# Row normalization of a two-layer graph network: the reciprocal root by one GpSimd power in place of a ScalarE root and a VectorE Newton step

### Which function is being tuned?

```python
def _layernorm(x, axis=-1, eps=1e-05):
    m = jnp.mean(x, axis=axis, keepdims=True)
    v = jnp.var(x, axis=axis, keepdims=True)
    return (x - m) / jnp.sqrt(v + eps)

# x: (16, 512, 128) f32, adj: (512, 512) f32
h = jnp.maximum(_layernorm(x, axis=-1), 0.0)
x = x + L0(h)    # h = h @ fc_in_w.T + b, then 8 Euler steps:
                 # f = sigmoid(alpha) * 0.5 * (adj @ h - h) + h @ (w * d @ w.T) - h + x0; h += f / 8
h = jnp.maximum(_layernorm(x, axis=-1), 0.0)
x = x + L1(h)    # attention over 256 edges, 4 heads, below
return x
```

```python
Xq = (H @ W_lin.T).reshape(bt, n, h, dh); Xv = (H @ W_val.T).reshape(bt, n, h, dh)
e = einsum(leaky_relu(Xq[:, src] + Xq[:, dst], 0.2), a) + log(A0[src, dst] + 1e-8)
attn = softmax of e over the edges that share src
Y = segment_sum(attn * Xv[:, dst], src);  out = Y @ W_out.T
```

### What was edited?

For every set of variances GpSimd raises variance + eps to the power -0.5 in one operation, with the exponents in a constant tile. ScalarE's square roots and VectorE's reciprocal and Newton step (five dependent operations) are gone, and the mean step has one dependent step fewer. The four powers of the setup stand on GpSimd ahead of the two indirect loads of the edge weights; that of a body stands between its normalizations of the third and the fourth batch. Where VectorE called the removed functions it now has a wait on the power in front of the first normalization.

```diff
-        NORM_STEPS = 8
+        NORM_STEPS = 2
@@ gpsimd
+            def rstd(o, var, count, done, cols=slice(0, GB * NT)):
+
+                pool.wait_ge(var, count)
+                pool.tensor_tensor(o, lnw[:, 3, cols], expo[:, 0:cols.stop - cols.start], ALU.pow).then_inc(done, 1)
...
+            def row_rstd(g):
+                rstd(norm2[:, 1, :], S.ln2_var, g + 1, S.ln2_std)
+
+            def end_rstd(h):
+                cols = slice(HALF * h, HALF * h + HALF)
+                rstd(norm2[:, 1, cols], end_var[h], 1, end_std[h], cols)
...
             def end_norm(h, t):
 
                 if t == 2:
-                    pool.wait_ge(end_ln[h], L2)
+                    end_rstd(h)
+                    pool.wait_ge(end_std[h], 1)
...
             def body(g, last):
                 gather_rows(g)
                 x0_norm(g, 2)
+                row_rstd(g - 1)
                 x0_norm(g, 3)
...
+            pool.memset(expo[:, :], -0.5).then_inc(S.iota_done, 1)
+            pool.wait_ge(S.iota_done, 9)
+            for g in range(NG):
+                first_rstd(g)
+            pick_edges()
             pool.wait_ge(S.tb_out, 1)
             add_bias(0)
+            pool.wait_ge(S.ln1_std, NG)
@@ scalar
-            def row_std(g):
-                act.wait_ge(S.ln2_var, g + 1)
-                act.activation(lnw[:, 4, :], lnw[:, 3, :], ACT.Sqrt).then_inc(S.ln2_std, 1)
...
                 blocks(g, 0, 0, 1)
-                row_std(l)
                 blocks(g, 0, 1, 4)
@@ vector
                 dve.wait_ge(step, count + 1)
-                tt(lnw[:, 1, cols], lnw[:, 1, cols], lnw[:, 1, cols], ALU.mult)
+                stt(lnw[:, 1, cols], lnw[:, 1, cols], 0.25, lnw[:, 1, cols], ALU.mult, ALU.mult)
+                ts(lnw[:, 2, cols], lnw[:, 2, cols], 1.0 / D, LN_EPS, ALU.mult, ALU.add)
                 ts(mean_out, lnw[:, 0, cols], 0.5, None, ALU.mult).then_inc(step, 1)
                 dve.wait_ge(step, count + 2)
 
-                stt(lnw[:, 2, cols], lnw[:, 1, cols], D / 4.0, lnw[:, 2, cols], ALU.mult, ALU.add).then_inc(step, 1)
-                dve.wait_ge(step, count + 3)
-                ts(lnw[:, 3, cols], lnw[:, 2, cols], 1.0 / D, LN_EPS, ALU.mult, ALU.add).then_inc(var, 1)
-
-            def norm_rstd(g, count, step, std, rstd_out, cols=slice(0, GB * NT)):
-
-                dve.wait_ge(std, g + 1)
-                dve.reciprocal(lnw[:, 5, cols], lnw[:, 4, cols]).then_inc(step, 1)
-
-                dve.wait_ge(step, count + 4)
-                tt(lnw[:, 0, cols], lnw[:, 5, cols], lnw[:, 5, cols], ALU.mult).then_inc(step, 1)
-                dve.wait_ge(step, count + 5)
-                tt(lnw[:, 0, cols], lnw[:, 0, cols], lnw[:, 3, cols], ALU.mult).then_inc(step, 1)
-                dve.wait_ge(step, count + 6)
-                ts(lnw[:, 0, cols], lnw[:, 0, cols], -0.5, 1.5, ALU.mult, ALU.add).then_inc(step, 1)
-                dve.wait_ge(step, count + 7)
-                tt(rstd_out, lnw[:, 5, cols], lnw[:, 0, cols], ALU.mult).then_inc(step, 1)
-
-                dve.wait_ge(step, count + NORM_STEPS)
+                tt(lnw[:, 3, cols], lnw[:, 1, cols], lnw[:, 2, cols], ALU.add).then_inc(var, 1)
...
             def row_norm(g, i):
 
+                if i == 0:
+                    dve.wait_ge(S.ln2_std, g + 1)
```

More of the change, by code:

```diff
@@ L86, in gnn_two_layers @@
         stats = sb("stats", [P, GB * NT, 6])
-        lnw = sb("lnw", [P, 6, GB * NT])
+        lnw = sb("lnw", [P, 4, GB * NT])
+        expo = sb("expo", [P, GB * NT])
         nodecol = sb("nodecol", [P, NT])
@@ L329, in _, with pick_edges, first_rstd @@
                 pool.tensor_tensor(Ml[:, t, :, :], Mf[:, t, :, :], Mh[:, t, :, :].bitcast(F32), ALU.subtract).then_inc(S.m_lo_first, 1)
[L331 to L335, removed]
+            def pick_edges():
+                pool.wait_ge(S.ed_flat, 1)
+                for t in range(ET):
+                    pool.indirect_dma_start(
+                        picked[:, t:t + 1], None, adj.rearrange("n (m o) -> (n m) o", o=1),
+                        bass.IndirectOffsetOnAxis(ap=flat[:, t:t + 1], axis=0)).then_inc(S.ed_picked, 16)
+            def rstd(o, var, count, done, cols=slice(0, GB * NT)):
+                pool.wait_ge(var, count)
+                pool.tensor_tensor(o, lnw[:, 3, cols], expo[:, 0:cols.stop - cols.start], ALU.pow).then_inc(done, 1)
+            def first_rstd(g):
+                n = GB * NT
+                rstd(rstd1[:, g * n:(g + 1) * n], S.ln1_var, g + 1, S.ln1_std)
+            def row_rstd(g):
[3 more added lines that the diff above has]
+                rstd(norm2[:, 1, cols], end_var[h], 1, end_std[h], cols)
             def add_bias(g):
@@ L879, in end_round @@
                 act.activation(Ch[:, t, half(h)], end_ht(t), ACT.Relu).then_inc(End.h_hi, 1)
-            def end_sqrt(h):
-                act.wait_ge(end_var[h], 1)
-                act.activation(lnw[:, 4, HALF * h:HALF * h + HALF], lnw[:, 3, HALF * h:HALF * h + HALF], ACT.Sqrt).then_inc(end_std[h], 1)
             def end_exponent(h):
@@ L921, in setup @@
                 stack_copy(4)
-                first_std(0)
                 square_copy(2, 1)
@@ L942, in square_copy @@
                 copy((M2h if j == 2 else M3h)[:, c, :], (PL + PA)[c][:, :]).then_inc(S.mt_hi, 1)
-            def first_std(g):
-                act.wait_ge(S.ln1_var, g + 1)
-                act.activation(lnw[:, 4, :], lnw[:, 3, :], ACT.Sqrt).then_inc(S.ln1_std, 1)
             def setup_z():
@@ L983, in first_body @@
                 setup_bias_rows(0)
-                first_std(1)
                 powers(0, 2, 0, 2)
@@ L991, in first_body @@
                 setup_bias_columns(1)
-                first_std(2)
                 powers(0, 3, 0, 2)
@@ L998, in first_body @@
                 blocks(0, 2)
-                first_std(3)
                 blocks(0, 3)
@@ L1051, in _ @@
             l = NG - 1
-            end_sqrt(0)
             for t in range(NT):
@@ L1055, in _ @@
             gather(l, 0, True)
-            end_sqrt(1)
             gather(l, 1, True)
@@ L1132, in first_mean @@
                 dve.wait_ge(S.ln1_done, g + 1)
+                if g:
+                    dve.wait_ge(S.ln1_std, g)
                 n = GB * NT
                 norm_mean(g * NORM_STEPS, S.ln1_step, S.ln1_var, mean1[:, g * n:(g + 1) * n])
-            def first_rstd(g):
-                n = GB * NT
-                norm_rstd(g, g * NORM_STEPS, S.ln1_step, S.ln1_std, rstd1[:, g * n:(g + 1) * n])
             def x0_norm(g, b):
@@ L1143, in x0_norm @@
                     dve.wait_ge(S.x0_lo, n)
+                if b == 0:
+                    dve.wait_ge(S.ln1_std, g + 1)
                 if b == 1 and g:
@@ L1197, in row_mean @@
                 dve.wait_ge(S.ln2_step, g * L2 + NT)
+                dve.wait_ge(S.ln1_std, NG)
                 norm_mean(g * L2 + NT, S.ln2_step, S.ln2_var, norm2[:, 0, :])
-            def row_rstd(g):
-                norm_rstd(g, g * L2 + NT, S.ln2_step, S.ln2_std, norm2[:, 1, :])
             def row_norm(g, i):
+                if i == 0:
+                    dve.wait_ge(S.ln2_std, g + 1)
                 for b in range(GB):
@@ L1295, in end_mean @@
                 norm_mean(NT, end_ln[h], end_var[h], norm2[:, 0, HALF * h:HALF * h + HALF], slice(HALF * h, HALF * h + HALF))
-            def end_rstd(h):
-                norm_rstd(0, NT, end_ln[h], end_std[h], norm2[:, 1, HALF * h:HALF * h + HALF], slice(HALF * h, HALF * h + HALF))
             def end_norm(h, t):
+                if t == 0:
+                    dve.wait_ge(end_std[h], 1)
                 if h:
@@ L1398, in setup @@
                 first_mean(0)
-                first_rstd(0)
                 square_low(2, 1)
@@ L1568, in first_body @@
                 powers(0, 2, 0, 1)
-                first_rstd(1)
                 powers(0, 2, 1, 2)
@@ L1582, in first_body @@
                 powers(0, 3, 0, 1)
-                first_rstd(2)
                 setup_edges_rank(2)
@@ L1595, in first_body @@
                 blocks(0, 3, 0, 1)
-                first_rstd(3)
                 blocks(0, 3, 1, 2)
@@ L1632, in body @@
                 blocks(g, 0, 1, 2)
-                row_rstd(l)
                 row_norm(l, 0)
@@ L1700, in _ @@
             end_first(1, 0)
-            end_rstd(0)
             end_norm(0, 0)
@@ L1714, in _ @@
             gather(l, 0, True)
-            end_rstd(1)
             gather(l, 1, True)
```

### What did one profiled run look like?

The page is one execution under the profiler, slowest core; times in us unless marked ns, Lnnn a source line. Parts: engine busy times, 40 slices in busy tenths (PEclk is TensorE's granted clock), DMA queues, the critical chain, the costliest instruction groups (busy, mean ns, idle before and its releaser), DMA issues.

```text
span 447.4 us, 5894 instructions
## 1 busy us (share of the span) xinstructions
PE 414.6 (93%) x2045; PEld 345.5 (77%) x2045; DVE 294.5 (66%) x837; ACT 146.6 (33%) x343; POOL 67.5 (15%) x72
## 2 busy tenths in 40 slices
PE   2999999999999889999999899999998999997757
PEld 2788867899778777888888778887887798894456
DVE  5879575875944974576458745754487357788783
ACT  2452323232323344423043444230334333413320
POOL 4000000004105101051051010510510005022000
PEclk9999999999999999999999999999999999998856
DMA  7800000000023000000250000002600000000202
GB/s 226 296 2 0 1 1 0 1 0 2 0 85 104 1 1 1 1 0 1 86 196 0 0 0 0 0 1 70 212 0 0 1 0 2 1 1 0 94 1 94
DMA packets 14055, 16.62 MB, mean 37 GB/s; under 512 B 1616, under 2 KB 9168, under 8 KB 14032
## 3 DMA queue, kind: packets, MB, share of 16 engines
q1 hardware_dynamic: 12288, 13.05, 8.7%
q0 software_dynamic: 1024, 3.15, 2.2%
q10 hardware_dynamic: 720, 0.13, 0.2%
HBM read 8.99 MB, written 7.34 MB: 36 GB/s over the span
## 4 chain that ended last, share of the span: by engine, by line
PE 73%; DVE 20%; issue 2%; ACT 2%; POOL 1%; DMA 1%; ACTq 0%; DVEq 0%; POOLq 0%
PE bank L408 20%; PE bank L409 20%; PE bank L410 20%; DVE rows L1082 4%; PE bank L634 2%; DVE B L1079 2%; DVE stats L1193 1%; DVE X L1079 1%; PE bank L546 1%; DVE lr L1082 1%; DMA lr<-in_d 1%; DVE B2l L1079 1%; PE bank L647 1%; DVE lnw L1079 1%; PE bank L703 1%
## 5 line engine op out<-in xcount | busy, mean ns | idle before, releaser
L1079 DVE TENSOR_TENSOR X<-bank,X 128x128 f32<-128x128 f32 (+4 forms) x104 | 41.5, 401 | 61.8 <-ACT B2h L798 41.6
L408 PE MATMUL bank<-Zh,Vh 128*128 128x384 f32 x192 | 66.8, 348 | 3.5 <-DVE B2l L1079 3.4
L409 PE MATMUL bank<-Zl,Vh 128*128 128x384 f32 x192 | 65.0, 338 | 0.0
L410 PE MATMUL bank<-Zh,Vl 128*128 128x384 f32 x192 | 64.9, 338 | 0.0
L408 PE MATMUL bank<-MT_hi,x0h 128*128 128x512 f32 x128 | 52.3, 408 | 0.0
L409 PE MATMUL bank<-MT_lo,x0h 128*128 128x512 f32 x128 | 50.6, 396 | 0.0
L410 PE MATMUL bank<-MT_hi,x0l 128*128 128x512 f32 x128 | 50.5, 394 | 0.0
L814 ACT ACTIVATE Vh<-bank 128x512 fp32r<-128x512 f32 x48 | 27.9, 595 | 58.9 <-PE bank L410 46.4
L408 PEld LDWEIGHTS bank<-Zh,Vh 128*128 128x128 f32 x192 | 36.0, 188 | 8.4 <-DVE B2l L1079 6.6
L798 ACT ACTIVATE B<-bank 128x128 f32<-128x128 f32 x64 | 17.6, 275 | 66.0 <-PE bank L410 66.0
L1079 DVE TENSOR_TENSOR Vl<-bank,Vh 128x512 fp32r<-128x512 f32 x32 | 21.7, 686 | 25.4 <-ACT Vh L814 25.4
(11 more groups left out here) (287 smaller groups left out, 841.5 us busy)
## 6 DMA issues: line engine op xcount, KB each, us to landing
X<-in_x SPq DMA_DIRECT2D x4, 1024.0 KB, 8.9
x_rows<-X SPq DMA_DIRECT2D x12, 256.0 KB, 2.4
out<-X SPq DMA_DIRECT2D x3, 1024.0 KB, 4.6
A<-in_adj SPq DMA_DIRECT2D x2, 512.0 KB, 4.8
out<-X SPq DMA_DIRECT2D x1, 512.0 KB, 2.8
out<-X SPq DMA_DIRECT2D x2, 256.0 KB, 2.2
rows<-x_rows,gidx POOLq DMA_INDIRECT x12, 4.1
irow<-in_src SPq DMA_DIRECT2D x1, 128.0 KB, 10.4
```

Source lines behind the costliest of these rows:

```text
L408: pe.matmul(o, ah, bh, start=start, stop=False)
L409: pe.matmul(o, ah, bl, start=False, stop=False)
L410: return pe.matmul(o, al, bh, start=False, stop=stop)
L1079: return dve.tensor_tensor(o, x_, y_, op)
```

### What were the times without the change?

| | before |
|---|---|
| median of 3 runs | 450.18 us |
| the profiled execution | 449.26 us, span 447.4 us |
| TensorE busy | 414.6 us (93%) |
| VectorE busy | 294.5 us (66%) |
| ScalarE busy | 146.6 us (33%) |
| GpSimd busy | 67.5 us (15%) |
| chain that ended last | PE 73%, DVE 20%, issue 2%, ACT 2% |

### What did the forecast say?

TensorE was taken to bound the kernel nearly everywhere, except after each group's row statistics, where it waits for VectorE. 450.2 less 3.6 us (bodies) and 1.6 us (tail) gave 445.0 us, range 442.6 to 448.2.

### Did it help?

New time over old: 1.006, so slower.

The kernel after takes 451.01 us (median of 16 runs, 449.56 to 453.51), the kernel before 448.96 us (16 runs, 445.14 to 450.65): a ratio of 1.006 with a 95% interval of 1.0034 to 1.0086 (the ratio is one of means; the medians differ by 2.05 us). It is slower by 0.6%, where 445.0 us had been forecast. The profiled execution took 449.73 us, its span is 447.9 us.

The account below looks back on a forecast made before the run.

Parts of the forecast that it names:

- the price of the power: GpSimd's power of 16 columns: estimated 0.3 to 1.2 us, beside the block's two VectorE operations, so rows start 0.8 to 1.7 us earlier.
- the way to the other side: GpSimd power in software, about 4 us, at three bodies and two halves: loses 7.5 us, about 458 us; chance of slower 0.07.
- What the change removes: Per body, ahead of the normalized rows: 0.72 us VectorE idling, 1.11 us reciprocal and Newton, about 0.2 us mean step; 2.0 us.
- What TensorE can win: In the bodies, little more than TensorE's wait for `ends`, up to 1.6 us each: taken as 1.2 us per body, 3.6 us.
- The tail: After the bodies, VectorE is on the chain ending last; power hidden behind statistics in the first half: 1.6 us for both halves.

### Why was the prediction wrong?

**Main cause.** The GpSimd power is long. It takes 2.94 us for 128x16 elements, where a product of the same size takes 0.22 us, and VectorE can do nothing of the stage until it is done. With the power replaced by that product (which leaves out the root), and every wait and order kept, the kernel took 439.25 us, a ratio of 0.981 (0.975 to 0.986) to the kernel before; with the power it is 1.006. The length of this one kind of small operation is worth 2.5% (0.981 / 1.006).

**The step that failed: the price of the power.** The forecast took the GpSimd product of 512 columns, 1.04 us, and allowed a power of 16 columns 0.3 to 1.2 us, which no row showed. It measured 2.94 us, and 1.65 us for 8 columns. The forecast had named a slow power as the way to the other side, with 4 us and 7 chances in 100. That chance was too small for the one term of the sum that no row priced. The range left such a price out as well. As a mechanism the named case was right, its length was too high: by its own sum (a power of 2.5 us breaks even, three bodies and two halves) 2.94 us would lose 2.2 us. That the whole kernel lost 2.7 us comes close by luck, since the bodies lost more, most of it through the clock, and the tail did not lose.

**What the change removes was sized right.** The forecast had 2.0 us removed per body: ScalarE's root in front of the block copies, five dependent VectorE operations, one dependent step of the mean. From the first operation on the statistics to the first normalized row it took 3.32 us before and 1.38 us with the product, 1.94 us less. The forecast took the whole of its power, 0.3 to 1.2 us, off the 2.0 us, although it had said that the power runs beside the block's two VectorE operations; the product of 0.22 us cost nothing there. With the power it took 4.01 us, 0.69 us more than before.

**What TensorE can win** the forecast bounded by little more than its wait for the `ends` tile, and it took 1.2 us per body. This held only roughly: the wait was 1.6 us long before, and with the product it fell to 0.2 us and the bodies were 1.8, 2.2 and 2.3 us shorter, about as much as the rows came earlier.

**What the forecast left out: the clock.** The later rows lengthen TensorE's wait for `ends` from 1.6 us to 2.8 to 3.0 us in bodies 2 and 3, and behind it the granted clock falls from its level of 2.4 GHz to that of 1.2 GHz. The stretch of 4 us behind the wait of the second body shows 0.57 of full clock on average, and a 384-column matmul takes 0.52 us in place of 0.34 us. With six matmuls put into that wait, so that TensorE idled 1.46 us there, the clock stayed whole behind it and bodies 2 and 3 were 1.77 and 1.60 us shorter, at equally late rows; the kernel took 447.63 us, a ratio of 1.0001 (0.9965 to 1.0037). Half clock is the larger part of the loss: of 2.16 and 1.93 us that these two bodies lost, the later rows alone explain 0.39 and 0.33 us. In the Trainium skill, "TensorE: Matmul & The Clock Gate", the section "What's actually happening", the array's clock has these two levels and follows how busy the array has recently been. The rows agree.

**In the first body** half clock appears too, but not at one place: in one profile ahead of the rows, behind a wait of 1.86 us for a block's low part, in the other behind the wait for `ends`, where that body was 1.4 us longer. The kernel before shows none in the bodies in either of its two profiles. A wait of 1.86 to 1.88 us stands at the first place in five profiles with the new root or its product, and half clock follows it in three of them; what decides was not isolated.

**The tail: little from earlier rows.** The forecast took 1.6 us from them, the power hidden. The first half's rows follow the first statistics operation after 2.66 us (2.83 before), the second half's after 3.54 us (3.78): 0.4 us in all. The power of 8 columns takes 1.65 us, and in the first half VectorE still idles 0.91 us for it. Yet from its last bias add to its end the kernel before took 73.6 us in both profiles, and the six profiles with the new tail 69.3 to 71.3 us. In the traces this is mostly clock: up to the end of the span the tail before has 24.2 us at half clock, three of the six have 11.3 to 11.5 us (tails of 69.3 to 69.5 us) and the other three 17.4 to 17.6 us (70.2 to 71.3 us). The removed operations stood between VectorE's copies for TensorE, and a TensorE wait of 2.05 us is now 1.50 us; half clock followed the longer one in both profiles of the kernel before, and follows the shorter one in none of the six. The tail was not tried alone.

**Not every execution of the kernel before has that long tail.** Of its 23 runs with a clock on record, the eight lowest took 444.70 to 445.27 us at a mean granted clock of 0.987, the nine highest 449.27 to 450.56 us at 0.965 to 0.973. The mean clock and the span make that 11.5 us at half clock in the former and 24 to 31 us in the latter, by our estimate. Both profiles are at 0.973. With bodies as long as in them, a run of 445 us would have a tail of about 69 us (a span of 443.0 us less 373.8 us up to the last bias add), no longer than that of the kernel after. So the shorter tail is a gain of the mean and hardly one over the lowest runs: the lowest of the kernel after is 449.56 us, 4.9 us above 444.70, about what its bodies are longer. The 11.5 us are also what the shortest of the new tails have. No execution near 445 us was profiled, so where its clock stays whole is not shown.

**The balance.** With ScalarE's root and VectorE's Newton step put back in the three bodies, and setup and tail left as changed, the kernel took 445.84 us, a ratio of 0.9952 (0.9916 to 0.9988). So the rest of the change gains about 0.5%, some 2.1 us, in the mean, and the power in the bodies costs 1.006 / 0.9952 = 1.011, some 4.8 us. The profiles agree: the three bodies together are 5.06 us longer than before. That leaves the kernel 0.6%, 2.7 us, slower in the mean.

**Work taken off other engines shows no gain of its own.** ScalarE loads its tables 4 times in place of 13, at 1.28 us each, and VectorE works 8.8 us less, and yet the kernel is slower. Neither engine sets the pace but for the few places named here; no run took the loads away alone. The Trainium skill, "ScalarE: Activation LUTs", the section "What ACT_TABLE_LOAD costs", gives the same 1283 ns for the load; the rows agree. The setup, where TensorE leads, took as long as before (108.5 and 108.8 us), although four powers of 2.9 us stand in it: a long operation costs nothing where nobody waits.

**Open.** Not shown are what decides about half clock in the first body, and what an execution of the kernel before near 445 us does differently.

### What carries over to other kernels?

Price an operation by a row of the same operation on the same engine; one product on GpSimd says nothing about a power there, and an unpriced term on a chain that VectorE and TensorE both wait for deserves the widest bound. Where an operation is long per column and its user takes the columns in order, cut it and wait only for the part that is needed first: the same power in two halves made 443.57 us, a ratio of 0.9898 (0.9848 to 0.9948), with more work on GpSimd. When a change lengthens a wait of TensorE, look at the granted clock behind it, and when it shortens one, too: it can be worth more than the wait. Where the runs of one kernel spread, put their granted clocks beside their times before a single profile is taken for the kernel.

### What did the runs show of the hardware?

- The GpSimd power takes 2.94 us for 128x16 elements (2.90 to 3.00 us in the setup) and 1.64 to 1.68 us for 128x8, f32; a product of 128x16 on the same engine takes 0.22 us, 13 times less. The Trainium skill, "GPSIMD Engine Reference", the section "Elementwise — side-by-side cycle accounting", puts an addition there at 2.6 cycles per element against about 1 on VectorE. No run here measures an addition of 128x16; the product and the power above are what the rows price.
- Behind TensorE's wait of 2.79 to 3.01 us for `ends` half clock followed in all five cases of the two profiles of the kernel after, and filling the wait gave back 1.77 and 1.60 us in the two that can be compared; behind the waits of 1.46 to 1.62 us at the same place it followed in none of the profiles.
- Useless matmuls in a wait can pay: six of them, 1.55 us of busy time, took the kernel from a ratio of 1.006 to one of 1.0001.
- The same write of 256 KB from SBUF to DRAM ahead of the first body's loads took 2.43 us from issue to landing in one execution and 4.14 us in another; the batch behind it came 1.6 us later, and TensorE waited 3.65 us in place of 1.86 us.
